# GpSimd's settled period in another order, and three moves in the fill, in a two-sided attention kernel

## What was changed

In settled periods GpSimd does cn of pair t+3 first, then the low part of x of pair t+1, then the chain of scalars, then attn; before, the chain came first, then the low part, cn and attn. ScalarE in those periods makes the high part of x before it takes attnT, not after it. In the fill, xn of pair 3 goes in front of the copy of ac in period 1 and xn of pair 4 moves from period 2 to the end of period 1 (of later pairs up to period 5 xn stands last in its period); cn of pair 4 moves on GpSimd from period 1 to period 2, behind the chain with y of pair 0; VectorE does the low part of ac ahead of the statistics of x in periods 1 and 2, and the inverted sums of pair 2 ahead of the transposes. The work itself is the same.

```diff
--- before.py
+++ after.py
@@ -42,7 +42,7 @@
 CN_RING = 6
 X_RING = 10
 TURNED_ON_PE = 2
-LOADS_AHEAD, X_STATS_AHEAD, RAW_STATS_AHEAD, SCALARS_AHEAD, XN_AHEAD = 2, 3, 4, 5, 6
+LOADS_AHEAD, X_STATS_AHEAD, RAW_STATS_AHEAD, SCALARS_AHEAD, XN_AHEAD = 2, 3, 4, 5, 1
 STATS_RING = 4
 X_TURNED_FROM = 10
 SETTLED = X_TURNED_FROM - 1
@@ -421,16 +421,26 @@
 
             def period(t):
                 chains = ahead(t, 3, SCALARS_AHEAD)
+                if settled(t):
+                    if is_pair(t + 3):
+                        normalise_c(t + 3)
+                    x_low(t + 1)
+                    scalars(chains[0], t)
+                    if t < PAIRS - 1:
+                        normalise_attn(t)
+                    return
                 if t == 0:
                     normalise_attn(t)
                 scalars(chains[0], t)
                 if t == 1:
                     normalise_attn(t)
-                if x_turned(t + 1):
-                    x_low(t + 1)
+                    return
+                if t == 2:
+                    normalise_c(t + 2)
+                    normalise_attn(t)
                 if is_pair(t + 3):
                     normalise_c(t + 3)
-                if 2 <= t < PAIRS - 1:
+                if 3 <= t < PAIRS - 1:
                     normalise_attn(t)
                 for k in chains[1:]:
                     scalars(k, t)
@@ -547,7 +557,8 @@
 
             def period(t):
                 w, v = t % 2, (t + 1) % 2
-                early = t == 0 or t == 1
+                xn_pairs = [p for p in ahead(t, 2, XN_AHEAD) if is_pair(p)]
+                xn_last = 2 <= t <= SCALARS_AHEAD
                 if t == PAIRS - 1:
                     take_attnT(t, v)
                     exponentials(t, w)
@@ -566,8 +577,8 @@
                     normalise_y(t)
                     return
                 if settled(t):
+                    x_high(t + 1)
                     take_attnT(t, v)
-                    x_high(t + 1)
                     if is_pair(t + 3):
                         normalise_x(t + 3)
                     ac_high(t, v)
@@ -592,22 +603,21 @@
                     make_o_hi()
                 if 0 <= t + 1 < TURNED_ON_PE:
                     take_cT(t, v)
-                leads = ahead(t, 2, XN_AHEAD)
-                if is_pair(leads[0]) and not early:
-                    normalise_x(leads[0])
+                if xn_pairs and not t == 0 and not xn_last:
+                    normalise_x(xn_pairs.pop(0))
                 if is_pair(t - 1):
                     ac_high(t, v)
                 if is_pair(t):
                     exponentials(t, w)
-                if is_pair(t + 2) and early:
-                    normalise_x(t + 2)
+                if t == 0:
+                    normalise_x(xn_pairs.pop(0))
                 if t == 2:
                     normalise_y(t)
                 if is_pair(t + 1):
                     take_uT(t, v)
                 if is_pair(t - 2) and not t == 2:
                     normalise_y(t)
-                for p in leads[1:]:
+                for p in xn_pairs:
                     normalise_x(p)
 
             run_periods(period, 3, 2, before={-2: make_q2T, -1: make_v2T})
@@ -847,17 +857,21 @@
                 if t == -1:
                     x_stats(2)
                     raw_stats(2)
+                if t in (1, 2):
+                    ac_low(t, v)
                 if t >= -1:
                     x_stats(ahead(t, 4, X_STATS_AHEAD)[0])
-                if is_pair(t - 1):
+                if is_pair(t - 1) and not t in (1, 2):
                     ac_low(t, v)
                 if t >= -1:
                     raw_stats(ahead(t, 4, RAW_STATS_AHEAD)[0])
+                if t == 2:
+                    invert_sums(t, w)
                 if TURNED_ON_PE <= t + 2 < PAIRS and t >= 1:
                     turn_c(t + 2)
                     if x_turned(t + 3):
                         turn_x(t + 3)
-                if is_pair(t):
+                if is_pair(t) and not t == 2:
                     invert_sums(t, w)
                 if t == 0:
                     turn_c(t + 2)
```

## The computation

```python
def _cma(x1, x2, ln1_g, ln1_b, ln2_g, ln2_b, Wq, bq, Wk, bk, Wv, bv, Wo, bo):
    scale = Wq.shape[1] ** (-0.5)
    x1n = _ln(x1, ln1_g, ln1_b)
    x2n = _ln(x2, ln2_g, ln2_b)
    q = x1n @ Wq + bq
    k = x2n @ Wk + bk
    v = x2n @ Wv + bv
    attn = softmax(einsum('bqe,bke->bqk', q, k) * scale)
    return einsum('bqk,bke->bqe', attn, v) @ Wo + bo

out_a = _cma(text, audio, ...)      # text = x, 64 x 128 x 256; audio = ctx_512, 64 x 128 x 128
out_v = _cma(text, video, ...)      # video = fside, 64 x 128 x 128
output = out_a + out_v + text
result = _ln(output, ln_g, ln_b) @ fc_W + fc_b + output
```

## Where the time went without the edit

| what | before |
|---|---|
| median of 3 runs | 268.94 us (268.23 to 269.75) |
| the profiled execution, time | 268.67 us |
| the profiled execution, span | 266.9 us |
| PE busy | 249.6 us (94%) |
| DVE busy | 219.7 us (82%) |
| ACT busy | 201.9 us (76%) |
| POOL busy | 194.3 us (73%) |
| DMA, all transfers | 54.73 MB, mean 205 GB/s |

### Its profile

The page is one execution under the profiler, slowest core; times in us unless marked ns, Lnnn a source line. Parts: engine busy times, 40 slices in busy tenths (PEclk is TensorE's granted clock), DMA queues, the critical chain, the costliest instruction groups (busy, mean ns, idle before and its releaser), DMA issues.

```text
span 266.9 us, 6558 instructions
## 1 busy us (share of the span) xinstructions
PE 249.6 (94%) x2046; PEld 239.8 (90%) x2046; DVE 219.7 (82%) x415; ACT 201.9 (76%) x566; POOL 194.3 (73%) x348
## 2 busy tenths in 40 slices
PE   7899989999999999999999999999999999999994
PEld 7886879999998999999999999999999999999983
DVE  3596879998999888888988888889988886865783
ACT  2767877889977777788777777897777777977640
POOL 1698896679677788888787887898787888755240
PEclk9999999999999999999999999999999999999999
DMA  6984456466678988787778878878889645452104
GB/s 179 332 241 134 120 170 207 124 174 184 198 239 253 307 265 264 228 254 237 241 235 247 271 226 256 243 238 228 243 233 269 205 158 191 166 162 81 41 22 137
DMA packets 61573, 54.73 MB, mean 205 GB/s; under 512 B 4705, under 2 KB 58721, under 8 KB 61538
## 3 DMA queue, kind: packets, MB, share of 16 engines
q1 hardware_dynamic: 61538, 54.30, 66.7%
HBM read 32.26 MB, written 22.02 MB: 203 GB/s over the span
## 4 chain that ended last, share of the span: by engine, by line
PE 68%; POOL 13%; DVE 6%; SPq 3%; DMA 3%; issue 3%; ACT 2%; DVEq 0%; POOLq 0%; ACTq 0%
POOL xT_lo L412 9%; PE bank_ac L1084 9%; PE bank_s L1047 9%; PE banks_xu L1016 7%; PE bank_y L1030 5%; PE bank_pT L938 5%; PE bank_y L1025 5%; PE bank_y L1026 5%; PE bank_f L979 5%; PE bank_f L991 5%; PE bank_f L978 5%; PE bank_cT L961 4%; DMA raw<-in_fside 2%; PE banks_xu L1003 1%; PE banks_xu L1004 1%
## 5 line engine op out<-in xcount | busy, mean ns | idle before, releaser
L396 POOL TENSOR_SCALAR cn<-raw,rstd,offset 128x128 f32<-128x128 f32 x128 | 56.5, 459 | 0.8
L383 POOL TENSOR_TENSOR rstd<-var_eps,minus_half 128x8 f32<-128x8 f32 (+2 forms) x37 | 54.3, 1469 | 2.9
L529 ACT ACTIVATE exps<-bank_s,neg_max 128x128 f32<-128x128 f32 x128 | 45.4, 379 | 1.4 <-DVE neg_max L684 1.4
L404 POOL TENSOR_TENSOR attn<-exps,inv_sum 128x512 f32<-128x512 f32 x31 | 32.4, 1046 | 15.5 <-DVE inv_sum L700 15.5
L501 ACT ACTIVATE attnT<-bank_pT 128x512 f32<-128x512 f32 x32 | 19.1, 596 | 32.1 <-PE bank_pT L938 31.9
L544 ACT ACTIVATE yn<-y,offset,rstd 128x256 f32<-128x256 f32 x63 | 35.3, 629 | 2.0 <-POOL offset L387 2.0
L516 ACT ACTIVATE xn<-x_ring,offset,rstd 128x256 f32<-128x256 f32 x64 | 34.7, 593 | 1.6 <-POOL offset L387 1.6
L751 DVE TENSOR_TENSOR y<-bank_y,x_ring 128x512 f32<-128x512 f32 x31 | 21.4, 689 | 16.8 <-PE bank_y L1030 16.3
L1003 PE MATMUL banks_xu<-xT_hi,m_hi 128*128 128x256 f32 x128 | 34.9, 302 | 0.1
L376 POOL TENSOR_TENSOR var_eps<-stats,counts_eps 128x8 f32<-128x8 f32 (+2 forms) x37 | 7.5, 204 | 37.5 <-DVE stats L760 29.8
L1084 PE MATMUL bank_ac<-attnT,cn 128*128 128x128 f32 x256 | 34.0, 276 | 0.4 <-ACT attnT L501 0.4
(11 more groups left out here) (148 smaller groups left out, 704.4 us busy)
## 6 DMA issues: line engine op xcount, KB each, us to landing
scratch<-turned SPq DMA_DIRECT2D x22, 512.0 KB, 3.0
mixed<-scratch SPq DMA_DIRECT2D x88, 128.0 KB, 3.5
x_ring<-in_x SPq DMA_DIRECT2D x32, 256.0 KB, 3.4
out<-result SPq DMA_DIRECT2D x31, 256.0 KB, 3.6
raw<-in_ctx SPq DMA_DIRECT2D x32, 128.0 KB, 3.4
raw<-in_fside SPq DMA_DIRECT2D x32, 128.0 KB, 3.6
scratch<-turned SPq DMA_DIRECT2D x8, 256.0 KB, 2.7
mixed<-scratch SPq DMA_DIRECT2D x32, 64.0 KB, 2.5
```

The lines of the kernel that those rows point to most:

```text
L383: pool.tensor_tensor(rstd[:, r, cols], var_eps[:, w, cols], minus_half[:, cols], ALU.pow).then_inc(rstd_done, 1)
L396: last = pool.tensor_scalar(cn[:, p % CN_RING, a, b, :], raw[:, p % RAW_RING, a, b, :], rstd[:, r, i:i + 1], offset[:, r, i:i + 1], ALU.mu ...
L529: last = act.activation(exps[:, w, i, :], bank_s[:, i * P:(i + 1) * P], ACT.Exp, bias=neg_max[:, w, i:i + 1], accum_out=exp_sum[:, w, i:i ...
```

## Expected

The prediction took a loop of waits, not any engine's own work, to bound the settled periods; 268.9 - 9.6 (TensorE's waiting) - 0.8 (the fill) = 258.5 us, with a range of 255.5 to 264.0 us.

## On the chip

Change in run time: -4.6%.

| what | before | after |
|---|---|---|
| median, same chip (before 4 runs, after 4) | 268.87 us (268.23 to 269.75) | 256.25 us (255.69 to 257.52) |
| ratio after to before | | 0.9535, 95% interval 0.9488 to 0.9582 |
| span of the profiled execution | 266.9 us | 253.9 us |
| one settled period, by TensorE's scores | 7.58 us | 6.88 us |

The change made the kernel 12.6 us faster. The busy times of three engines hardly move; the spaces between their instructions do.

The account below looks back on a forecast made before the run.

Parts of the forecast that it names:

- The loop: Settled periods: waits through y's statistics, GpSimd's chain, low part of x, TensorE's products and y's addition set the 7.58 us period.
- TensorE becomes the bound, at 6.93 us: Settled periods: with the chain out of the way, TensorE's period can fall from 7.58 by 0.65 to 6.93 us.
- 80% of TensorE's 12.0 us of waiting is gained, 9.6 us: Whole span: of the 12.0 us TensorE stood waiting for the low part of x, 9.6 us is counted as gain.
- bounds close by: Settled periods: attn wanted some 0.6 us sooner, can start about 0.3 sooner; VectorE's 0.83 us wait shrinks to about 0.2.
- cn in GpSimd's idle time: Settled periods: cn fills the 1.11 us GpSimd stood idle before the chain; no separate gain was given.
- The fill: First periods: attn of pair 2 no longer stands behind cn of pair 5; most of a 0.84 us wait goes, 0.8 us.
- The way to the other side: Late chain delays yn and attnT; each of 22 settled periods grows 0.2 us, giving 273 us; slower by over 0.5%: 0.04.

## Looking back

### Why the prediction was right

The forecast was 258.5 us with a range of 255.5 to 264.0; 256.25 was measured.

The main cause of the gain is that GpSimd's chain of scalars no longer stands between the statistics of y and the low part of x that TensorE waits for. That let TensorE's period fall from 7.58 to 6.88 us.

- **The loop.** The prediction said that a loop sets the settled period: y's statistics, GpSimd's chain of scalars, the low part of x, TensorE's products, y, its statistics again. Right: with GpSimd's old order alone put back into the changed kernel it took 269.04 us, the time of before (268.86), with the period back at 7.57 us. Where the chain gets shorter by itself, in period 28 of the kernel before (the power takes 0.70 us on two columns, 1.65 on eight), the period falls from 7.59 to 6.88 us.
- **TensorE becomes the bound, at 6.93 us.** Right: 6.88 us, and TensorE is 100% busy from 100 to 200 us, against 94% before.
- **80% of TensorE's 12.0 us of waiting is gained, 9.6 us.** This term was too small. The settled part gave 12.65 us in the traces, 0.67 us in each of 19 periods (with the settled orders alone, and the old fill, the median fell by 11.4 us), a little more than the 12.0 us listed before as the weight loads' wait for the low part. The prediction held back a fifth for bounds close by, attn (the softmax) and VectorE; they were close, but none held TensorE up: attn ended 0.11 us before TensorE's weight loads for it, and VectorE's wait of 0.83 us for y went to none, where 0.2 us was forecast, without a new wait for TensorE. The matmuls' own waits for the low part, 8.1 us on the page before, would have given too little. With the whole 12.65 us and the fill's 0.5 the sum is 268.87 - 12.65 - 0.5 = 255.7 us. The forecast had the one term 3.05 us too small and the other 0.3 us too large, so a small part of its closeness is two errors against each other.
- **cn in GpSimd's idle time.** The prediction had cn (the normalised sides) fill the 1.11 us of idleness. It does, but the time isn't won by that: with cn first and the chain still ahead of the low part the kernel took 273.08 us, slower than before the change; with the low part first, then chain and cn, it took 258.60. The place of the chain brings some 10 us of the gain. With cn in front it is 2.35 us more; in the trace without it GpSimd stood 0.44 to 0.61 us for the high part of x directly behind attn, and attn, behind cn, came late for TensorE. How much of the 2.35 us is that and how much the timing of transfers, which began the two longest periods of that trace, wasn't separated.
- **ScalarE's high part of x ahead of attnT.** The prediction gave it no term, and none shows: with that order put back the kernel took 255.95 us, against 256.25 with the full change.
- **The fill (the first periods, before the settled ones), 0.8 us.** Too large: the lead was 0.54 us at the scores of pair 3. The wait for attn of pair 2 fell from 0.84 to 0.20 us, as said, but the one for attn of pair 1 grew from 0.41 to 1.34 us: TensorE came to it earlier, and attn itself, which hangs on the inverted sums, started at 30.12 us against 30.01. What it is worth in the median is open: without the fill's moves the kernel took 257.66 us, which the spread of the runs doesn't set apart from 256.25.
- **The way to the other side.** The prediction's way to a slower kernel was that a late chain would make yn (the norm of y) late and yn would make attnT (the copy of the turned attn) late. It did not happen: the chain ended at 149.48 us, yn started at 149.96 without waiting for it, and attnT waited for TensorE 0.2 us at most.

### What to carry to other kernels

When every engine of a pipelined kernel has idle time in each period, look for a loop: add up, from one wait to the next, until you are back at the first instruction one period later. If the legs add up to the period, only what is in the loop counts; moving a long chain, which is not wanted until late, behind the short operation that the bottleneck waits for can give the whole wait. The rest of the order still matters: here the same move with cn left behind the chain gave 10.3 us instead of 12.6. Filling an engine's idle time is no gain in itself: put in front of the chain while the chain still stood ahead of the low part, the same 1.75 us of work made this kernel 4.2 us slower than it had been (one run).

### What the runs showed of the hardware that I had not expected

GpSimd's power on 128 partitions takes 0.70 us for 2 columns, 1.36 for 6 and 1.64 for 8 (means of 5, 6 and 26 in the trace before), while the additions and products beside it take 0.20 us for any of these widths. So here its time grows with the width even at a few columns, and theirs doesn't. And the transfers went from 243 to 269 GB/s between 100 and 200 us without holding up TensorE. Only around the start of the settled part did its matmuls wait for one: once for 0.19 us with the full change, once for 0.51 with GpSimd's old order put back, once for 1.02 with the settled orders alone, and not in the other four traces. Why it differs so wasn't followed.
